# A two-layer graph attention kernel: the order in which an adjacency block fills the partitions

**Trace summary.** How to read it: one execution, slowest core, us unless ns; L and a number is a source line. 1 busy time by engine, 2 the same in 40 slices (tenths; PEclk the granted TensorE clock), 3 DMA queues, 4 the chain that set the end, 5 groups by cost and what they waited for, 6 DMA issues and landing times.

```text
span 900.0 us, 24265 instructions; the slowest of 8 cores (889.2 to 900.0 us)
## 1 busy us (share of the span) xinstructions
PE 726.5 (81%) x10782; PEld 675.8 (75%) x10782; DVE 709.6 (79%) x1277; ACT 179.7 (20%) x394; POOL 231.8 (26%) x127
## 2 busy tenths in 40 slices
PE   7978969888878879787878968787887888787893
PEld 2667868777868778687877868787886878777873
DVE  0599768898786886978688697878779697878967
ACT  4669951010010101001010100101010010102025
POOL 0000013345123060602306060431506051240600
PEclk9999999998999999999999999999999999999997
DMA  8989999998999999999999999999999999999900
GB/s 263 340 278 305 337 340 345 317 338 264 296 334 337 313 341 337 336 324 332 319 316 337 325 335 324 334 341 330 342 317 343 335 337 323 339 342 332 327 3 24
DMA packets 44376, 279.11 MB, mean 310 GB/s; under 512 B 5232, under 2 KB 6640, under 8 KB 11760
## 3 DMA queue, kind: packets, MB, share of 16 engines
q1 hardware_dynamic: 43552, 277.43, 92.3%
q10 hardware_dynamic: 720, 0.13, 0.1%
HBM read 277.02 MB, written 0.52 MB: 308 GB/s over the span
## 4 chain that ended last, share of the span: by engine, by line
DVE 36%; DMA 28%; PE 26%; issue 6%; ACT 2%; POOL 1%; DVEq 0%; SPq 0%; ACTq 0%
DMA raw<-adj 27%; DVE masks L982 16%; PE psum L489 15%; PE psum L560 6%; DVE late L1127 6%; DVE late L1145 2%; DVE late L1096 2%; PE psum L408 2%; POOL late L1313 1%; DVE y L1014 1%; DVE stats L994 1%; ACT own L703 1%; PE psum L426 1%; DVE rows L987 1%; DVE late L1076 1%
## 5 line engine op out<-in xcount | busy, mean ns | idle before, releaser
L489 PE MATMUL psum<-rows,masks 128*128 128x129 f16 (+1 forms) x8192 | 529.8, 223 | 147.1 <-DVE masks L982 134.4
L489 PEld LDWEIGHTS psum<-rows,masks 128*128 128x128 bf16 x8192 | 497.3, 99 | 169.6 <-DVE masks L982 163.7
L982 DVE TENSOR_SCALAR masks<-raw,wg 128x2048 bf16<-128x2048 int32 (+1 forms) x250 | 342.1, 1379 | 74.2 <-DMA raw<-adj 63.9
L1313 POOL TENSOR_TENSOR late<-own,late 128x512 bf16<-128x512 fp8e4 x112 | 216.5, 1949 | 582.4 <-DVE late L1127 582.4
L560 PE MATMUL psum<-late 128*128 128x129 f16 x1792 | 122.5, 224 | 6.2 <-POOL late L1313 3.5
L1127 DVE SCALAR_TENSOR_TENSOR late<-es_bc,neg_ed,own 128x512 bf16<-128x512 f32 x112 | 114.3, 1036 | 4.8 <-PE psum L560 3.9
L560 PEld LDWEIGHTS psum<-late 128*128 128x128 bf16 x1792 | 111.8, 100 | 7.2 <-POOL late L1313 7.2
L715 ACT ACTIVATE staged<-psum 128x258 f32<-128x258 f32 (+1 forms) x30 | 11.4, 385 | 468.8 <-PE psum L489 468.8
L1145 DVE SCALAR_TENSOR_TENSOR late<-late,factors,psum 128x387 f32<-128x387 f32 (+1 forms) x112 | 46.4, 474 | 54.0 <-PE psum L560 54.0
L703 ACT ACTIVATE own<-masks 128x2048 fp8e4<-128x2048 bf16 x32 | 59.9, 1899 | 4.6 <-DVE masks L982 4.6
L1096 DVE SCALAR_TENSOR_TENSOR late<-h,weights,late 128x128 f16<-128x128 f32 x128 | 36.1, 345 | 0.6
(11 more groups left out here) (139 smaller groups left out, 372.8 us busy)
## 6 DMA issues: line engine op xcount, KB each, us to landing
raw<-adj SPq DMA_DIRECT2D x242, 1024.0 KB, 10.5
late<-adj SPq DMA_DIRECT2D x10, 1024.0 KB, 13.0
own<-xT SPq DMA_DIRECT2D x16, 256.0 KB, 8.2
x_in<-x SPq DMA_DIRECT2D x16, 256.0 KB, 11.0
raw<-adj SPq DMA_DIRECT2D x8, 256.0 KB, 5.5
masks<-adj SPq DMA_DIRECT2D x1, 1024.0 KB, 11.5
rows<-adj SPq DMA_DIRECT2D x1, 1024.0 KB, 13.9
out<-masks SPq DMA_DIRECT2D x1, 256.0 KB, 2.3
```

Source lines behind the costliest of these rows:

```text
L489: last = nc.tensor.matmul(psum[:, sum_bank(c, half), pair * DE:pair * DE + width], mask[:, t * CW + i * P:t * CW + (i + 1) * P], rows[:, b ...
L982: nc.vector.tensor_scalar(masks[:, n % MASKS, part], raw_block(n)[:, part], 0.0, mask_w[:, b:b + 1], ALU.is_gt, ALU.mult).then_inc(masks_r ...
L1313: nc.gpsimd.tensor_tensor(mask1(c, s, 1), own[:, half, c * CT + t], mask1(c, s, 0), ALU.subtract).then_inc(mask_d_ready, 1)
```

**Old kernel.**

- median of 3 runs: 900.19 us (898.13 to 921.83)
- profiled execution: span 900.0 us, cores 889.2 to 900.0 us
- TensorE, VectorE, ScalarE, GpSimd busy: 81%, 79%, 20%, 26%
- queue of SyncE's transfers: 43,552 packets, 277.43 MB, 92.3% of 16 engines' span
- chain that ended last: VectorE 36%, DMA 28%, TensorE 26%, issue 6%
- granted TensorE clock, mean, of all cores: 0.960 to 0.973

**Computes.**

```python
# x: (8192, 128) f32, adj: (8192, 8192) int32 of 0 and 1
def layer0(x, adj, W, b, a):
    h = tanh(x @ W + b); inp = x @ W
    e = (h @ a)[:, 0]
    valid = sum(h, axis=1) != 0
    mask = (adj > 0) & valid[None, :]
    w = where(mask, exp(e[None, :] - rowmax), 0)
    return (w / sum(w, axis=1)) @ inp
def layer1(x, adj, W, a):
    h = x @ W
    e = leaky_relu((h @ a[:D])[:, None] + (h @ a[D:])[None, :], 0.01)
    return elu(softmax(where(adj > 0, e, -1e12), axis=1) @ h)
x = layernorm(x + layer0(x, adj, ...))
x = layernorm(x + layer1(x, adj, ...))
```

**Change tried.** The same contiguous 1 MB block is taken as (tile, partition, 512 destinations): one partition now gets four pieces of 2 KB, 256 KB apart, and neighbouring partitions get neighbouring pieces. The last two blocks' quarter transfers, which had pieces of 2 KB at a pitch of 8 KB, now read neighbouring pieces too. In a block the source node g * 128 + r thus stands in place r * 4 + g, and everything that is indexed by source follows: VectorE copies x @ W0 out of PSUM into xT_sb in that order, and TensorE turns those copies instead of multiplying by W0 again; the scores, x1T and the spread of the own rows' terms are written in that order or out of it by ScalarE. For the two own chunks four matmuls of one column are added.

```diff
+    def by_source(nodes):
+        return nodes.rearrange("p (g r) -> p g r", g=GROUP)
+    def in_order(places):
+        return places.rearrange("p (r g) -> p g r", g=GROUP)
+    def pieces_of(c, b):
+        return adj[c, b].rearrange("p t w -> (p t w)").rearrange("(t p w) -> p t w", t=GROUP, p=P)
...
                 if n < WHOLE:
-                    sp.dma_start(raw_block(n), adj[c, b].rearrange("p t w -> p (t w)")).then_inc(adj_landed[slot], 16)
+                    sp.dma_start(raw_block(n).rearrange("p (t w) -> p t w", t=GROUP), pieces_of(c, b)).then_inc(adj_landed[slot], 16)
                 else:
                     for t in range(GROUP):
-                        sp.dma_start(raw_block(n)[:, t * CW:(t + 1) * CW], adj[c, b, :, t]).then_inc(
+                        sp.dma_start(raw_block(n)[:, t * CW:(t + 1) * CW], pieces_of(c, b)[:, t]).then_inc(
                             tile_landed[(n - WHOLE) * GROUP + t], 16)
...
             def hidden(q):
                 pe.wait_ge(xT_landed[q], 16)
                 if q >= GROUP:
-                    pe.wait_ge(tanh_done, q - GROUP + 1)
+                    pe.wait_ge(inpT_ready, q - GROUP + 1)
...
             def inputs(q, tiles=range(CT)):
                 if 0 in tiles:
-                    if q == 1:
-                        pe.wait_ge(tanh_done, C - 1)
+                    pe.wait_ge(inpT_ready, C - 1 if q == 1 else q + 1)
...
                 for t in tiles:
-                    last = nc.tensor.matmul(psum[:, inp_bank(q), t * P:(t + 1) * P],
-                                            xT_sb[:, q * CW + t * P:q * CW + (t + 1) * P], W0_sb[:],
-                                            start=True, stop=True, skip_group_check=True)
+                    last = nc.tensor.transpose(psum[:, inp_bank(q), t * P:(t + 1) * P],
+                                               xT_sb[:, q * CW + t * P:q * CW + (t + 1) * P], ident[:])
...
+                if c < OWN:
+                    for t in range(CT):
+                        nc.tensor.matmul(psum[:, BANK_B, ES_AT + t:ES_AT + t + 1], in_order(x1T[:])[:, t], W1_sb[:, D:D + 1],
+                                         start=True, stop=True, skip_group_check=True)
...
-            nc.scalar.activation(e_rows, psum[:, 4], ACT.Copy).then_inc(scores_staged, 1)
+            nc.scalar.activation(in_order(e_rows), by_source(psum[:, 4]), ACT.Copy).then_inc(scores_staged, 1)
...
-                    nc.scalar.activation(x1T[:], psum[:, BANK_A], ACT.Copy, accum_out=x1_tot[:, c:c + 1]).then_inc(x1T_ready, 1)
+                    nc.scalar.activation(in_order(x1T[:]), by_source(psum[:, BANK_A]), ACT.Copy,
+                                         accum_out=x1_tot[:, c:c + 1]).then_inc(x1T_ready, 1)
...
-                    nc.scalar.activation(es_bc[:, c], psum[:, STEP_BANKS[0]], ACT.Copy)
+                    nc.scalar.activation(by_source(es_bc[:, c]), in_order(psum[:, STEP_BANKS[0]]), ACT.Copy)
                     act.wait_ge(h_stored, c + 1)
-                    nc.scalar.activation(es_own[:, c * CT:(c + 1) * CT], h[:, :, D], ACT.Copy).then_inc(es_stored, 1)
+                    nc.scalar.activation(es_own[:, c * CT:(c + 1) * CT], psum[:, BANK_B, ES_AT:ES_AT + CT], ACT.Copy).then_inc(es_stored, 1)
...
+            def keep_inputs(q):
+                dve.wait_ge(tanh_done, q + 1)
+                nc.vector.tensor_copy(in_order(xT_sb[:, q * CW:(q + 1) * CW]), by_source(psum[:, q % GROUP])).then_inc(inpT_ready, 1)
+            for q in range(10):
+                keep_inputs(q)
             dve.wait_ge(weights1_landed, 16 * WEIGHTS1_DMAS)
             dve.wait_ge(projections_ready, 1)
             nc.vector.tensor_tensor(W1_sq, W1_sb[:, 0:D], W1_sb[:, 0:D], ALU.mult).then_inc(squares_ready, 1)
+            for q in range(10, C):
+                keep_inputs(q)
```

More of the change, by code:

```diff
@@ L134, in gat_kernel @@
         MEAN_BANK = SUM_BANKS[2]
+        ES_AT = 2 * DE
         def sum_bank(c, half):
@@ L291, in gat_kernel @@
         inp_stored = sem("inp_stored")
+        inpT_ready = sem("inpT_ready")
         squares_ready = sem("squares_ready")
@@ L735, in store_x1 @@
                 if c < LAST:
-                    nc.scalar.activation(x1T[:], psum[:, BANK_A], ACT.Copy, accum_out=x1_tot[:, c:c + 1]).then_inc(x1T_ready, 1)
+                    nc.scalar.activation(in_order(x1T[:]), by_source(psum[:, BANK_A]), ACT.Copy,
+                                         accum_out=x1_tot[:, c:c + 1]).then_inc(x1T_ready, 1)
                 else:
-                    nc.scalar.activation(x1T[:], psum[:, BANK_A], ACT.Copy).then_inc(x1T_ready, 1)
+                    nc.scalar.activation(in_order(x1T[:]), by_source(psum[:, BANK_A]), ACT.Copy).then_inc(x1T_ready, 1)
             def store_h(c):
```

**After the run.** Slower: a run takes 4.3% more time than it did.

| | before | changed |
|---|---|---|
| median | 902.08 us (4 runs) | 939.08 us (4 runs, 938.34 to 941.8) |
| ratio, 95% interval | | 1.0426 (1.04 to 1.0452) |
| packets of SyncE's queue | 43,552 | 141,088 |
| bytes of that queue | 277.43 MB | 277.43 MB |
| DMA in the chain that ended last | 28% | 48% |

What follows compares the result with a forecast made beforehand. DMA transfers were taken to bound the loop: 10 us added for 2 KB packets at 330 GB/s, 2 us less for waits not ending with a transfer, nothing for copies or turning, giving 908 us, between 872 and 945 us.

Steps and rivals of the forecast that it cites:

- DMA sets the pace of the loop: Loop: DMA engines busy 97 to 100% at 330 to 334 GB/s, TensorE and VectorE 40 to 41 of 50 us.
- the change is judged by the rate of its transfers: Loop: bytes stay the same, packets of 8 KB become four of 2 KB, so the transfer rate decides first.
- 2 KB packets would run at 330 GB/s: Loop, rate from the quarter transfers at the end: 1% slower than 334 GB/s, 10 us added over some 810 us.
- The 2 us taken off: Loop: 2 us less than the transfer term, as not every wait in it ends with a transfer.
- The other stretch: Start, x coming in with 2 KB per partition at 319 GB/s: would make the loop 4.7% slower, 38 us; not taken.
- slower by over 2%: Whole kernel: outcome given chance 0.35, against 0.4 for within 2% and 0.25 for faster by over 2%.
- the copies take 0.7 us each: Ahead of the loop: VectorE's 16 copies of 128x512, 11 us in all, fit its 14.71 us idle; nothing counted.
- turning costs the same as the matmul it replaces: TensorE, ahead of the loop: turning replaces a matmul of equal size and should cost the same.
- ScalarE's reordered writes are off the path: ScalarE: its reordered writes, like the eight small matmuls, are off the path; no time added.
- neighbouring pieces might suit the memory: Loop, rival: memory holds it, not packets; 346 GB/s sheds 28 us, ending near 870 us; faster by over 2%: 0.25.

**Why the prediction was right in direction and wrong in size.**

**The main cause.** The adjacency came in packets of 2 KB instead of 8 KB, and every extra packet cost the loop 6 to 7.6 ns of a DMA engine's time. A packet's own duration was 9 ns plus 37.5 ns for each KB at the median of every size from 4 B to 8 KB, so 8 KB took 336 ns as four packets and 309 ns as one. The DMA engines were busy for 98 to 99% of the loop before and 99 to 101% after, so there was hardly any slack to take the loss, and it stands in the span: the mean rate of the cores' loop fell from 333.6 to 318.9 GB/s, which for 268.4 MB is 37.1 us, and the kernel went from 902.08 to 939.08 us. With the new reading alone, put into the kernel of before, it took 945.61 us; with all of the change but the reading, 904.01 us against the 902.76 us of the kernel before in the same rounds.

**That DMA sets the pace of the loop, and that the change is judged by the rate of its transfers:** right. VectorE's masks waited 63.9 us for adjacency before and 110.2 us after, while their own work stayed at some 340 us.

**That 2 KB packets would run at 330 GB/s, 1% under the 334 of the loop, and add 10 us:** this step failed. That cutting the packets slows the loop was right; the term was mis-sized by nearly four times, 10 us for 37. With it the forecast came to 908 us; the measured 939.08 us lie 31 us above it, though inside the stated range of 872 to 945 us. The 2 us taken off because not every wait ends with a transfer didn't show either. The 330 GB/s came from 4 us of one core. The packets there were indeed nearly all of 2 KB (18 of 656 had 8 KB), but stretches of 4 us can't carry a difference of 1%: here are four of them in a row from the kernel before, core 6, with nearly all their bytes in packets of 8 KB, busy 0.96 to 1.02 and 303 to 360 GB/s.

```profile
416.00:420.00 4.00, 1.76 (x17) 1.77 (x18) 3.11 (x7) 0.00 (x0) 0.03 (x1) 0.72 1.00 326
420.00:424.00 4.00, 2.98 (x41) 2.81 (x39) 4.00 (x3) 0.00 (x0) 3.55 (x2) 0.85 1.02 360
424.00:428.00 4.00, 4.00 (x72) 4.00 (x70) 4.00 (x5) 0.00 (x0) 3.19 (x2) 1.00 0.99 307
428.00:432.00 4.00, 4.00 (x72) 3.95 (x68) 4.00 (x3) 0.00 (x0) 3.38 (x3) 1.00 0.96 303
```

Two microseconds more of the same quarter transfers already gave another number, 321 GB/s, near the truth:

```profile
848.00:854.00 6.00, 4.31 (x74) 4.31 (x75) 5.78 (x9) 1.29 (x4) 2.07 (x1) 1.00 0.99 321
```

**The other stretch, 319 GB/s while x came in, worked out as 38 us more and then set aside** because its pieces lie 32 KB apart: that was the number that held. It was passed over for a reason of addresses, and addresses turned out not to matter: with 2 KB packets whose partitions follow one another at 16 KB the kernel took 949.81 us, hardly different from the change. That the two agree so well is in part luck, since 2 us at the start are no better a sample: over 8 to 11 us the eight cores showed 293 to 327 GB/s. It was still the only reading without 8 KB packets, and its cost had the right size. Two readings as far apart as 10 and 38 us called for a forecast between them; the prediction named both and gave 0.35 to slower by over 2%, the outcome that came. The trace of before held a better source, the durations of single packets: in its loop 17,330 packets of 2 KB took 84 ns at the median and those of 8 KB 309 ns. Four times 84 is 27 ns more, and for the 2,032 packets of 8 KB that an engine gets that is 55 us, an estimate that is too high by half, as it counts no slack, but no longer lets the change pass for 1%.

**That the copies take 0.7 us each, fit into VectorE's idle start and cost nothing:** the conclusion held and the duration didn't. They took 1.09 us, with writes that step 16 bytes. They ran back to back in groups, the first mask came 1.6 us later over the cores, and with all of the change but the reading the ratio was 1.0001 (0.997 to 1.0032).

**That turning costs the same as the matmul it replaces, and that ScalarE's reordered writes are off the path:** the first missed to the good side, 12.2 us busy instead of 16.7; the second held, though each such write of a chunk took 1,103 ns instead of 597. Neither shows in that same ratio.

**That neighbouring pieces might suit the memory and lift the rate towards the 359 GB/s seen for 5 us:** refuted. That number too came from a short stretch; no core of any run held more than 335 GB/s through its loop. With the pieces in that order the loop ran at 316 to 319 GB/s.

The Trainium skill, in "DMA: Bandwidth & Descriptors", section "Why small descriptors are slow (HBM only)", names a fixed overhead of about 3 cycles for each packet inside the DMA engine and 32 bytes of metadata for each operation. At the 850 MHz that the same page gives for the fabric, 3 cycles are 3.5 ns, an estimate; the runs show 6.0 to 7.6 ns by the loop's rate and 9 ns in a packet's own duration, of the same order and larger. The page's example is a packet of 256 bytes, where the overhead is 27%; here it is worth 4% at 2 KB, as the engines had hardly any slack to hide it. Its page on "HBM Reference", section "Specifications (TRN2)", puts a core's share of memory, with both cores of a pair reading, at some 358 GB/s; the loop's 332 to 335 GB/s stay under that. Were the memory alone the limit, one would expect a price inside the engine to be hidden, at least in part. The loss with 4, 2 and 1 KB is nearly proportional to the extra packets, and what packets take beyond their median stayed at 72 to 79 ns for 8 KB. That speaks against memory as the only limit, and is argued, not shown.

**What stays open.** The runs show a price per packet, not where in the chain of reading, passing on and writing it arises. An engine gives 393 ns to 8 KB on average, 21 GB/s, where the median packet takes 309 ns; what makes the others longer is not shown, and no kernel was run that leaves its neighbours' memory idle. The small spread at 2 KB, 6.0 to 7.6 ns in three kernels, is open too: two of them read in the same order and still differ (6.0 and 7.3 ns), the median packet took 84 ns in all three, and the intervals of their times overlap.

**What to carry to other kernels.**

Where the DMA engines are busy all the time, count the packets: one contiguous piece of the source was one packet here, and each extra one took 6 to 7.6 ns of an engine's time, so cutting pieces of 8 KB into 2 KB cost 4% and into 1 KB 11%. An index order that is to be changed is better changed where the data is laid out or in idle compute time (sixteen copies and some strided writes were free here) than by cutting transfers. And a rate that a forecast of 1% hangs on must be read over hundreds of microseconds and all cores: over 4 us the same steady loop showed anything from 303 to 360 GB/s. The median duration of single packets of each size is steadier, and one trace that has both sizes gives it.

**What the hardware showed that was not expected.**

- A write that steps 16 bytes nearly doubled a pass over PSUM: ScalarE's store of x1T, 128x512 f32, took 597 ns with contiguous writes and 1,103 with a step of four elements, and VectorE's strided copy of the same shape took 1,087. A read from PSUM with the same step cost nothing: ScalarE's pass into es_bc, of the same shape and with contiguous writes, took 598 ns where its contiguous read had taken 599. The Trainium skill, "SBUF — State Buffer", section "Door 1: The DMA port swizzle (why `[64,N]` ≈ `[32,N]`)", says that SBUF has lines of 16 bytes and that each access in a new line pays; at this step every element falls in a new line, and the writes in the two traces agree.

Rows of x1T's store and of the pass into es_bc, before and then after (durations least, median, largest, in ns):

```profile
L736 ACT ACTIVATE x1T<-psum x15: 597/597/599, 101.3 to 819.6; 128x512 f32<-128x512 f32 x15
...
L751 ACT ACTIVATE es_bc<-psum x2: 598/599/600, 108.1 to 156.3; 128x512 f32<-128x512 f32 x2
```

```profile
L752 ACT ACTIVATE x1T<-psum x15: 1082/1102/1121, 107.6 to 859.2; 128x512 f32<-128x512 f32 x15
...
L768 ACT ACTIVATE es_bc<-psum x2: 597/598/598, 116.9 to 170.3; 128x512 f32<-128x512 f32 x2
```

- A turn of 128x128 f32 by TensorE is one matmul in the records (64 for 16 chunks, 337 ns each in the kernel with all of the change but the reading), while the f32 multiplication that it replaced was two (128, 281 ns each): 12.2 us busy instead of 16.7.
- The DMA share counts an engine as busy just the same with small packets: 0.98 to 0.99 at 332 to 335 GB/s, and 0.99 to 1.01 at 291 to 299 GB/s. A full share says who is the bottleneck, not that its rate is the best that it has.
